# A new order for the first head group of a causal attention: its first six score-maxima tiles alternate with projections, and a table gives the turns

**Trace summary.** One profiled execution on the slowest core, in us unless ns is written; L12 is line 12 of the kernel. 1 busy time (PEld: TensorE's weight loads), 2 busy tenths in 40 slices (PEclk: granted clock), 3 DMA queues, 4 the chain that ended last, 5 costly groups with the idle time before them and its releaser, 6 DMA issues. The chain is left out here.

```text
span 2136.0 us, 36371 instructions
## 1 busy us (share of the span) xinstructions
PE 1955.2 (92%) x13222; PEld 1465.4 (69%) x13222; DVE 1439.6 (67%) x3130; ACT 1187.2 (56%) x2135; POOL 350.3 (16%) x445
## 2 busy tenths in 40 slices
PE   7999978999999999999995799999999999869996
PEld 6788847889888888888884345555554454446775
DVE  4677646767676777767664567687787677447886
ACT  2444437868686777768651346566566555613322
POOL 1222201000000000000002111040140020114554
PEclk9999989999999999999997669999999989879998
DMA  4311020000000000000021421232321323111110
GB/s 153 98 53 48 21 83 11 11 1 21 1 21 11 11 21 1 11 1 11 1 62 42 80 52 23 41 50 61 52 45 41 57 51 77 41 59 35 60 40 25
DMA packets 69694, 84.47 MB, mean 40 GB/s; under 512 B 15416, under 2 KB 60304, under 8 KB 69264
## 3 DMA queue, kind: packets, MB, share of 16 engines
q1 hardware_dynamic: 68064, 81.22, 15.5%
q10 hardware_dynamic: 1456, 0.93, 0.2%
HBM read 39.91 MB, written 16.78 MB: 27 GB/s over the span
## 5 line engine op out<-in xcount | busy, mean ns | idle before, releaser
L2025 DVE TENSOR_REDUCE soft_mx<-soft_bank 128x1 f32<-128x512 f32 (+3 forms) x640 | 378.2, 633 | 143.5 <-PE soft_bank L1722 96.7
L1903 ACT ACTIVATE soft_pT<-soft_psS 128x1024 f32<-128x1024 f32 (+3 forms) x384 | 295.2, 808 | 155.8 <-PE soft_psS L1753 107.0
L1139 DVE TENSOR_TENSOR attn_pT<-attn_ring,attn_pT 128x512 fp32r<-128x512 f32 (+1 forms) x320 | 218.8, 684 | 134.5 <-ACT attn_pT L1060 134.4
L1060 ACT ACTIVATE attn_pT<-attn_ring 128x512 fp32r<-128x512 f32 (+1 forms) x320 | 194.2, 607 | 136.4 <-PE attn_ring L1008 69.0
L1117 DVE TENSOR_REDUCE attn_nmax<-attn_psS 128x1 f32<-128x616 f32 x256 | 203.8, 797 | 55.2 <-PE attn_psS L83 53.5
L1712 PE MATMUL soft_bank<-keep_ks,soft_qs 48*128 48x512 f32 (+3 forms) x768 | 165.4, 450 | 50.4 <-DVE soft_mx L2025 40.8
L1050 ACT ACTIVATE soon_prob<-soon_prob,attn_rinv 128x616 f32<-128x616 f32 x256 | 203.7, 831 | 0.0
L1041 ACT ACTIVATE soon_prob<-attn_psS,attn_nmax 128x616 f32<-128x616 f32 x256 | 200.3, 787 | 5.5 <-DVE attn_nmax L1117 5.0
L1712 PEld LDWEIGHTS soft_bank<-keep_ks,soft_qs 48*128 48x128 f32 x768 | 77.1, 201 | 176.9 <-DVE soft_mx L2025 132.0
L1008 PE MATMUL attn_ring<-share_ident,soon_prob 128*128 128x128 f32 (+1 forms) x1280 | 191.2, 272 | 1.0 <-DVE attn_pT L1139 0.6
L1767 PE MATMUL soft_psO<-soft_pT,soon_prob 128*32 128x512 f32 (+3 forms) x1536 | 178.7, 540 | 0.0
(11 more groups left out here) (333 smaller groups left out, 4234.9 us busy)
## 6 DMA issues: line engine op xcount, KB each, us to landing
soft_qs<-pass_qk SPq DMA_DIRECT2D x180, 64.0 KB, 2.3
keep_ks<-pass_qk SPq DMA_DIRECT2D x180, 64.0 KB, 2.4
x_layer<-attn_xn SPq DMA_DIRECT2D x12, 512.0 KB, 2.9
fold_x_all<-in_x SPq DMA_DIRECT2D x4, 1024.0 KB, 13.3
keep_xT<-in_xT SPq DMA_DIRECT2D x4, 1024.0 KB, 7.6
out<-moe_acc SPq DMA_DIRECT2D x16, 256.0 KB, 2.1
share_xs<-x_layer SPq DMA_DIRECT2D x3, 1024.0 KB, 5.9
share_xs<-x_layer SPq DMA_DIRECT2D x6, 512.0 KB, 3.8
```

Source lines behind the costliest of these rows:

```text
L1060: nc.scalar.activation(pT[0][0:rows, g % PT_RING, :], ring[at["p", u, j] % RING][0:rows, :], ACT.Copy).then_inc(p_hi, 1)
L1139: nc.vector.tensor_tensor(pT[1][0:rows, g % PT_RING, :], ring[at["p", u, j] % RING][0:rows, :], pT[0][0:rows, g % PT_RING, :].bitcast(F32) ...
L1903: nc.scalar.activation(pT[:, (2 * u + z) % 4, :, 0:wd], psS[z][:, :, 0:wd], ACT.Exp, scale=SCALE3).then_inc(exp_done, 1)
L2025: nc.vector.tensor_reduce(heads, bank[at[name] % RING3][:, 0:len(zs) * wd].rearrange("p (z w) -> p z w", w=wd), X, ALU.max).then_inc(dve_r ...
```

**Old kernel.**

| | before |
|---|---|
| median of 3 runs | 2136.89 us (2135.75 to 2139.31) |
| the profiled execution's own time | 2137.78 us |
| its span in the trace | 2136.0 us |
| PE busy in the span | 1955.2 us (92%) |
| DVE busy | 1439.6 us (67%) |
| ACT busy | 1187.2 us (56%) |
| POOL busy | 350.3 us (16%) |
| mean granted clock of TensorE | 0.942 |

**Reference program.**

```python
x = _layernorm(x + _L0_attn_ref(x, ...))     # LoRA attention over 256 channels
x = _layernorm(x + _L0_xattn_ref(x, ctx_768, ...))   # cross attention, 8 heads of 128
# third sublayer:
q_in = _apply_rope(xh, sin, cos).reshape(B, S, E)
k_in = q_in
v_in = x
q = (q_in @ Wq.T + bq).reshape(B, S, H, D)
k = (k_in @ Wk.T + bk).reshape(B, S, H, D)
v = (v_in @ Wv.T + bv).reshape(B, S, H, D)
scores = jnp.einsum('bqhd,bkhd->bhqk', q, k) * scale
scores = jnp.where(causal[None, None], scores, jnp.asarray(-jnp.inf, dtype=scores.dtype))
attn = jax.nn.softmax(scores, axis=-1)
ctx = jnp.einsum('bhqk,bkhd->bqhd', attn, v).reshape(B, S, E)
attn_out = ctx @ out_proj_w.T + out_proj_b
x1 = _layer_norm(x + attn_out, ln1_w, ln1_b)
...   # gates, top 2 of 8 experts, second layer norm
```

**Modification.** Only the order of the names in group 0 changes; the names themselves, and the list from group 1 on, are the same. Before, fills 0 to 5 of group 0 stand one behind the other, and the transpose of their maxima, a value item and a projection follow. After it, the two projections qk(1,0) and qk(1,1) stand ahead of the fills, and behind each of the six fills comes one name of: x(1,0), x(1,1), v(2), v(3), qk(3,0), qk(3,1). The hand-made loop for group 0 is gone, and group 0 is dealt out by a first row of `TURNS3`, whose f stream holds the other 14 fills of group 0, then "mf" and "mt" of its second chunk, then the 20 fills of group 1.

```diff
 TURNS3 = (
+    'fffqfqfqffqfffffffqffqfqfqqfqqfqfqqfqfqfqfqffqqfqqqfqfqqfqfqqfqfqqfqqfqqqffqq',
...
     order = [name for name, _ in rotated(0, 0)] + [("rot", 1, 1)] + first[:2] + [name for name, _ in rotated(0, 1)] + [("first",)] + first[2:]
-    order += [name for name, _ in values(0, 0)] + behind[:CT] + others[:1]
-    order += early + [("mt", 0, 0), behind[CT], others[1]] + [("s", *quads[0], z) for z in range(2)]
-    for G in range(1):
...
-            if G == 0 and i < TPC:
-                n = 4 * i
-                order += [late[n]]
-                if i + 1 < TPC:
-                    order += [("s", *quads[u + 1], z) for z in range(2)]
-                order += late[n + 1:n + 2] + [("pv", *quads[u])] + late[n + 2:n + 3]
-                if i == 0:
-                    order.append(behind[CT + 1])
-                order += late[n + 3:n + 4]
-                if i + 1 == TPC:
-                    order += [("mf", 0, 0), ("mt", 0, 1), others[2], side[0][1], others[3]]
-                    order += [("s", *quads[u + 1], z) for z in range(2)]
...
-    for G in range(1, PHASES):
+    order += [name for name, _ in values(0, 0)] + others[:2]
+    for name, filler in zip(early, behind + others[2:4]):
+        order += [name, filler]
+    order.append(("mt", 0, 0))
+    for G in range(PHASES):
         b, g = divmod(G, GROUPS)
         mine = [q for q in quads if q[0] == G]
-        q_items = []
+        q_items = [("s", *quads[0], z) for z in range(2)] if G == 0 else []
...
         side = []
+        f_items = [name for name, _ in fills(G + 1)] if G + 1 < PHASES else []
+        e_items = []
+        if G == 0:
+            f_items = late + [("mf", 0, 0), ("mt", 0, 1)] + f_items
+            e_items = []
...
-        streams = {"q": iter(q_items), "f": iter([name for name, _ in fills(G + 1)] if G + 1 < PHASES else []),
-                   "e": iter([name for name, _ in side]), "w": iter(pieces)}
-        for turn in TURNS3[G - 1]:
+        streams = {"q": iter(q_items), "f": iter(f_items),
+                   "e": iter(e_items + [name for name, _ in side]), "w": iter(pieces)}
+        for turn in TURNS3[G]:
             order.append(next(streams[turn]))
```

More of the change, by code:

```diff
@@ L1406, in attention_order3 @@
             q_items.append(("pv", *quad))
-            if i == 0:
+            if G > 0 and i == 0:
                 q_items.append(("mt", G, 1))
-            if i == 1:
+            if G > 0 and i == 1:
                 q_items.append(("rt", G - 1, 1))
```

**Estimate beforehand.** The prediction took TensorE, waiting for banks that VectorE reads, to bound group 0. Its terms, 6 (fill waits) + 1 (transpose's wait) - 1 (exponentials) + 2 (clock) = 8 us saved, gave 2129 us, range 2117 to 2137 us.

**After the run.**

| | before | changed |
|---|---|---|
| median | 2138.1 us of 4 runs (2135.75 to 2140.42) | 2120.2 us of 4 runs (2115.57 to 2123.02) |
| the profiled execution's own time | 2137.78 us | 2115.57 us |
| its span | 2136.0 us | 2113.8 us |
| mean granted clock of TensorE | 0.942 | 0.952 |

The profiled execution of the changed kernel is the fastest of its four, so the two traces differ by more, 22.2 us; they are read here for where the time goes, and the medians for how much.

What follows compares the result with a forecast made beforehand.

Steps and rivals of the forecast that it cites:

- the clock term: Clock half from 1220 to 1240 us; denser order might bring full clock back some 10 us sooner, about 2 us.
- What bounds the stretch: From about 1148 to near 1268 us, taken as group 0, TensorE leads but waits for banks VectorE reads, 14.4 us.
- The saved waits: In group 0, 6 of 14.4 us of fill waits and 1 us of transpose wait go; exponentials return 1 us.
- Where the saving lies: At the six early fills, a one-bank item behind each fills idle time; with the transpose's wait, about 5 us go.
- The other side: Late fills hold half clock longer, exponentials limit the group's second half: about 2140 us; slower by over 0.2%: chance 0.09.

**Why the prediction named the right direction and sized the clock term wrongly.**

The prediction was 2129 us, a gain of 8 us, in a range of 2117 to 2137 us. Measured were 2120.2 us and a gain of 17.9 us: inside the range, and more than twice the forecast.

**The main cause.** The gain is TensorE's granted clock, from the second half of group 0 into the start of group 1. From the end of the first value projections to the fourth step of group 1 the same some 609 matmuls are busy for 91.3 us before and 72.0 us after, at mean clocks of 0.63 and 0.83. That is 19.3 of the 24.0 us by which this stretch is shorter in the two traces; the other 4.6 us are idle time. Before, the clock was half (1.2 GHz) for 48 us on end, from 1213 to 1261 us; behind the second transpose of the maxima of the changed kernel it was lost for only 3.9 us. The same two matmuls of a fill take 0.79 us at half clock and 0.50 us at full. That the clock is worth this much time was shown by adding work: the kernel before, in its own order, with 76 matmuls of zeros put behind its fills, ran at a mean clock of 0.95 in the stretch and took 2122.5 us, where it takes 2135.5 us without them (ratio 0.9946, 0.9922 to 0.997).

The Trainium skill, "TensorE: Matmul & The Clock Gate", says in "Part 1: The HAM clock gate" that the array is throttled by default and that activity releases it. The trace agrees where matmuls were added (0.63 to 0.95), but in the 48 us at half clock TensorE was busy for 43.28 us and the clock was not released. The Trainium skill's section "A second HAM failure mode: psum-queue depth-cycling" on the same page tells of a kernel that cycles through PSUM banks, and whose short idle spells make the clock swing between its two levels. The trace agrees in part: no wait in the 48 us at half clock was longer than 0.9 us. But the clock did not swing in them, and the run with more such waits behind the second transpose (7.5 against 4.7 us) had the higher clock there (0.89 against 0.61).

**What bounds the stretch: right.** TensorE was said to lead and to wait for banks that VectorE reads. It did, for 14.4 us before and 11.4 us after. The stretch is not all group 0, as the prediction took it: group 0 ends at 1254.1 us before and 1235.5 us after, and the first four steps of group 1 fill the rest.

**The saved waits: near in sum, not in their terms.** The prediction had 6 us of fill waits and 1 us of the transpose's wait go, and 1 us come back by the exponentials. The fill waits fell by 3.0 us, half of that. The waits of the two transposes (1.4 and 1.1 us) went, and the waits for the exponentials, from which 1 us more was expected, went too (2.8 us). At the alternating items 4.0 us came, where 1.1 us had been at such items before. By idle time it is 4.6 us net, against 6; that the sum comes near is in part luck.

**Where the saving lies: wrong.** The prediction credited about 5 us of the 7 to an item behind each of the six early fills. The idle time ahead of the second transpose is the same before and after (13.2 and 13.1 us); what was saved lies behind it. With those alternations alone and the old order behind them the kernel took 2139.2 us against 2135.5 us (ratio 1.0022, 1.0008 to 1.0035). It saved 2.6 us of waits for the maxima, and then stood 5.6 us for the DMA of the maxima, because the items moved ahead were what had covered it. In the changed kernel fills stand behind the first transpose and put-off scores and values with fills behind the second, and no wait for this DMA is left. With the table alone and no alternations the kernel took 2118.0 us (ratio 0.9918, 0.9894 to 0.9942), which is the whole gain within the interval. With the table behind them the alternations shorten the first part by 3.3 us in the traces (49.3 to 46.0 us), which the medians neither show nor exclude.

**The clock: the step that failed.** The prediction saw the half clock from 1220 to 1240 us and took full clock to come back some 10 us sooner, worth 2 us. It came back for nearly all of the 48 us, and the whole stretch has 19.3 us less busy time in the traces. The 2 us are low even for those 10 us: at 17.38 busy us in 20, and 0.51 us in place of 0.79 for the same matmuls, they come to 3 us. The numbers for a larger term were at hand. By the same two durations the 17.38 us would be about 11.2 us at full clock, above VectorE's 10.51 us, so some 6 us were at stake in those 20 us; over the 48 us at half clock, with TensorE busy for 43.28 us and VectorE for 25.20, it is some 15 us. Both are estimates from the trace of the kernel before. What the prediction lacked was a reason for how long the half clock lasts.

**What in the table does it.** Before, the scores and values of all four first steps were done ahead of the second transpose of the maxima. In the table only the scores of two steps and the values of one stand there; the scores of two and the values of three are put off, so that 417 matmuls in place of 381 stand behind the transpose, beside about the same work of VectorE (56 against 58 instructions). With the table's first half and the old blocks behind it (two halves of scores, values, two fills) the kernel took 2119.1 us (ratio 0.9924, 0.9899 to 0.9949), although TensorE waited there longer for the maxima than in the kernel before (7.5 against 4.7 us). With the old first half and a fine deal of the remaining items it took 2124.0 us (ratio 0.9948, 0.9926 to 0.9971), with the waits unchanged in sum (4.9 us). So neither the number nor the sum of the waits tells what the clock does; each rearrangement alone brings over half of the gain, and they don't add up. Why the clock holds in one order and not in the other stays open beyond that.

**The other side.** The prediction feared that the crowded run of late fills would hold the clock down for longer and that the exponentials would limit the rest. The first came true while the run lasted (0.50 from 1190 to 1200 us), but the clock was back at 1204.7 us. The second did not: no wait for an exponential is left in the stretch. Made to wait for the maxima behind six fills of its second half, the changed kernel took 2124.7 us, 4.5 us more by the medians, so six such gaps don't undo the gain.

**What to carry to other kernels.**

Where TensorE is at half clock and nearly always busy, the stretch isn't near its limit: price what it would take at full clock, bounded by the next engine's work, and count that as the stake of a reordering. A cheap test of it is to add matmuls of zeros behind the items that wait: if the kernel gets faster although it does more, as here from 2135.5 to 2122.5 us, the time hangs on the clock. When an item is moved into a gap, look at what it covered where it stood, here a DMA, for which TensorE then waited twice, 5.6 us together.

**What the runs showed of the hardware that was not expected.**

In the kernel before, TensorE was busy for 43.28 of 48 us, with no wait above 0.9 us, and was granted half clock throughout. With 76 matmuls added and none taken away, the kernel got 13 us faster. The kernel before, with the same instructions each time, ranged from 2125.7 to 2146.8 us over 16 executions. In one set of its runs the time follows the mean granted clock: 2126.15 us at 0.949, 2135.45 us at 0.943 and 2140.1 us at 0.940. A difference of some 10 us between two single profiles of such a kernel is therefore no evidence by itself.
